# Term rows through memory and a mask turned by a transposing DMA, in a four-layer graph kernel

**Profiler page.** One profiled execution on the slowest core, in us unless ns is written; L12 is line 12 of the kernel. 1 busy time (PEld: TensorE's weight loads), 2 busy tenths in 40 slices (PEclk: granted clock), 3 DMA queues, 4 the chain that ended last, 5 costly groups with the idle time before them and its releaser, 6 DMA issues.

```text
span 1291.8 us, 26291 instructions
## 1 busy us (share of the span) xinstructions
PE 1243.9 (96%) x8278; PEld 1026.0 (79%) x8278; DVE 982.3 (76%) x3896; ACT 1018.5 (79%) x2785; POOL 921.7 (71%) x1870
## 2 busy tenths in 40 slices
PE   6899999999999999999999999999999999999987
PEld 5677888787888888888888888888888887787775
DVE  2477787877877788888777878777888877787774
ACT  2588888887888888888888888888888888878842
POOL 4576777777787777778777877877877678676631
PEclk8999999999999999999999999999999999999999
DMA  6001111101111101111110011110011120000000
GB/s 207 2 26 34 34 42 34 30 21 42 42 42 42 34 18 33 42 42 42 42 42 20 23 42 42 42 42 26 10 33 42 33 67 20 23 26 18 18 33 25
DMA packets 43579, 47.84 MB, mean 37 GB/s; under 512 B 11184, under 2 KB 38960, under 8 KB 43440
## 3 DMA queue, kind: packets, MB, share of 16 engines
q1 hardware_dynamic: 41856, 44.44, 11.8%
q10 hardware_dynamic: 1584, 1.71, 0.5%
HBM read 37.62 MB, written 8.52 MB: 36 GB/s over the span
## 4 chain that ended last, share of the span: by engine, by line
PE 66%; ACT 11%; DVE 10%; POOL 9%; issue 2%; SPq 1%; DMA 1%; DVEq 0%; POOLq 0%
PE ps L545 11%; PE ps L557 9%; PE ps L607 8%; PE ps L564 7%; PE ps L649 7%; PE ps L661 5%; PE ps L670 4%; PE ps L620 4%; ACT z L773 4%; PE ps L585 3%; DVE z L843 3%; PE ps L636 3%; POOL val L496 2%; PE ps L599 2%; ACT z L697 2%; POOL z L474 2%
## 5 line engine op out<-in xcount | busy, mean ns | idle before, releaser
L474 POOL TENSOR_SCALAR z<-z,rec 128x256 f32<-128x256 f32 x768 | 362.5, 492 | 142.6 <-DVE rec L920 127.7
L773 ACT ACTIVATE z<-z,neg_max 128x256 f32<-128x256 f32 x512 | 253.9, 501 | 31.1 <-DVE neg_max L909 30.8
L545 PE MATMUL ps<-ident,z 128*128 128x128 f32 x1792 | 237.5, 274 | 8.8 <-POOL z L519 5.4
L545 PEld LDWEIGHTS ps<-ident,z 128*128 128x128 f32 x1792 | 204.2, 141 | 34.6 <-issue 10.0
L909 DVE CUSTOM_DVE_ANT_0 z<-ps,mask_n 128x256 f32<-128x256 f32 x512 | 185.3, 418 | 41.7 <-PE ps L620 37.3
L697 ACT ACTIVATE z<-z,cols 128x256 f32<-128x256 f32 x320 | 137.8, 499 | 23.4 <-DVE neg_max L850 23.2
L843 DVE CUSTOM_DVE_ANT_0 z<-pT,mask_t 128x256 f32<-128x256 f32 x256 | 147.9, 635 | 1.4 <-DMA pT<-passing 1.4
L761 ACT ACTIVATE pT<-ps 128x1024 f32<-128x1024 f32 x128 | 129.7, 1017 | 23.0 <-PE ps L636 12.1
L519 POOL TENSOR_SCALAR z<-z,neg_max 128x256 f32<-128x256 f32 x128 | 65.4, 521 | 89.8 <-ACT z L697 89.6
L564 PE MATMUL ps<-val,pT 128*128 128x259 f32 x512 | 124.8, 388 | 3.2 <-ACT pT L790 2.9
L767 ACT ACTIVATE z<-z,neg_max 128x256 f32<-128x256 f32 x256 | 126.7, 500 | 0.3
(11 more groups left out here) (87 smaller groups left out, 2606.4 us busy)
## 6 DMA issues: line engine op xcount, KB each, us to landing
pT<-passing SPq DMA_DIRECT2D x32, 512.0 KB, 4.4
x_in<-in_x SPq DMA_DIRECT2D x32, 256.0 KB, 5.1
qkT<-in_adj SPq DMA_DIRECT2D x32, 256.0 KB, 2.7
out<-x_run SPq DMA_DIRECT2D x32, 256.0 KB, 4.0
w_sb<-in_L_gnn_W SPq DMA_DIRECT2D x3, 256.0 KB, 8.0
w_sb<-in_L_gnn_W SPq DMA_DIRECT2D x1, 512.0 KB, 7.7
passing<-cols SPq DMA_DIRECT2D x32, 4.0 KB, 2.0
pT<-in_L_gnn_a ACTq DMA_DIRECT2D x2, 128.0 KB, 4.9
```

The source lines that it names most:

```text
L474: made = op.tensor_scalar(z[s][:, h % 4, t, :], z[s][:, h % 4, t, :], factor(h, t), 0.0, ALU.mult, ALU.add)
L545: done = tr(halves(b)[:, m, t * P:(t + 1) * P], z[s][:, h % 4, t, m * P:(m + 1) * P], ident[:])
L773: made = fn(z[s][:, h % 4, t, :], z[s][:, h % 4, t, :], ACT.Exp, scale=-1.0, bias=neg_max1[s][:, h, t:t + 1], accum_out=sum1[s][:, h, t:t ...
```

**Old kernel.**

| | before |
|---|---|
| time, median of 3 runs (lowest to highest) | 1290.32 us (1289.22 to 1290.39) |
| the profiled execution's own time | 1293.55 us |
| its span in the profile | 1291.8 us |
| PE busy | 1243.9 us (96%), 8278 instructions |
| PEld busy | 1026.0 us (79%) |
| DVE busy | 982.3 us (76%) |
| ACT busy | 1018.5 us (79%) |
| POOL busy | 921.7 us (71%) |
| mask step of a score stage on DVE, 128x256: median from PSUM, from SBUF | 421 ns, 620 ns |
| ACT copy of the turned mask (`mtE`), median | 592 ns, 32 times |

**Computes.**

```python
# layer 0; layer 2 has the same form twice (4 heads, then 1), layer 3 once, without a projection
Wh = h @ W
s_i = Wh @ a[:256, 0]; s_j = Wh @ a[256:, 0]
e = leaky(s_i[:, :, None] + s_j[:, None, :])
e = where(adj > 0, e, -9e15)
attention = softmax(e, axis=1)
h_prime = leaky(attention @ Wh)
# layer 1: attention with 8 heads, softmax(q @ k.T / sqrt(32)) under the same mask
```

**Modification.** The three single rows (`rw0`, `rw3`, `rw4`) and their banks of PSUM go. SyncE writes each term's 256 values to memory (`wr0`, `wr3`, `wr4`) and reads them back to all 128 partitions (`br0`, `br3`, `br4`), into the same part of `pT` that layer 2 uses. The mask is turned by two transposing DMAs of each graph (`mtd`) on the same queue, and `mt`, `mtE` and the 16-bit identity go. The planned times of all steps, and so the order on each engine, are new; the spare transposes on TensorE (`SPARE_TURNS`) are set at other steps, 284 in place of 150.

```diff
-        START = (0.0, 38.38, 77.3, 115.92, 154.1, 193.01, 231.45, 270.05, 308.72, 347.24, 385.85, 424.45, 463.05,
+        START = (0.0, 37.42, 74.26, 111.3, 148.23, 185.21, 222.18, 259.22, 296.11, 333.1, 370.01, 406.99, 443.9,
...
         SPARE_TURNS = {
-            ("hT0", 0): 50, ("ou0", 1): 9, ("hT1", 0): 9, ("tz0", 0): 9, ("tz1", 0): 3, ("tz2b", 29): 4,
-            ("ou3", 29): 3, ("pj3", 30): 15, ("tz2_0", 31): 6, ("tz3b", 30): 5, ("rw4", 31): 28, ("tz3b", 31): 9,
+            ("hT0", 0): 50, ("hT0", 1): 5, ("ou0", 0): 36, ("hT1", 0): 29, ("tz0", 0): 3, ("tz1", 0): 6,
+            ("pj0", 2): 3, ("tz0", 1): 5, ("wo", 31): 6, ("pj3", 30): 15, ("tz2_1", 31): 32, ("tz2_0", 31): 11,
+            ("tz3b", 28): 10, ("ou4", 28): 4, ("tz2b", 31): 10, ("tz3b", 30): 28, ("tz3b", 31): 31,
         }
...
+            def hand_out(s, nth, heads, src):
+                sp.dma_start(passing[s, nth, 0:N * heads].rearrange("(t p h) -> p t h", p=P, h=heads), src,
+                             allow_slow_non_contiguous=True).then_inc(passed_out[s], 16)
+
+            def take_in(s, nth, heads, g):
+                sp.wait_ge(passed_out[s], passed(("z0", "z2", "z3", "z4")[nth], g))
+                sp.dma_start(terms[s][:, 0:N * heads], passing[s, nth, 0:N * heads].partition_broadcast(P)).then_inc(
+                    passed_in[s], 16)
...
+                elif name == "mtd":
+                    sp.wait_ge(pool_steps[s], at["masks", g])
+                    for r in range(T):
+                        sp.dma_start(mask_t[s][:, :, r * P:(r + 1) * P], mask_n[s][:, r, :], transpose=True).then_inc(
+                            mask_turned[s], 16)
+                elif name == "wr0":
+                    sp.wait_ge(act_steps[s], at["pjE0", g])
+                    hand_out(s, 0, 1, val[s][:, :, D:D + 1])
+                elif name == "br0":
+                    if g >= len(SLOTS):
+                        sp.wait_ge(dve_steps[s], at["z4", g - len(SLOTS)])
...
+                    take_in(s, 0, 1, g)
...
+                elif name == "wr3":
+                    sp.wait_ge(act_steps[s], at["pjE3", g])
+                    hand_out(s, 2, 1, val[s][:, :, D:D + 1])
+                elif name == "br3":
+                    sp.wait_ge(dve_steps[s], at["z2_0", g])
+                    sp.wait_ge(dve_steps[s], at["z2_1", g])
+                    take_in(s, 2, 1, g)
+                elif name == "wr4":
+                    sp.wait_ge(dve_steps[s], at["c4", g])
+                    hand_out(s, 3, 1, cols3[s][:, :, 0:1])
+                elif name == "br4":
+                    sp.wait_ge(dve_steps[s], at["z3", g])
+                    take_in(s, 3, 1, g)
...
-                if name == "mt":
-                    pe.wait_ge(pool_steps[s], at["masks", g])
-                    to = ps[:, b, :].bitcast(bf16)
-                    for t in range(T):
-                        for r in range(T):
-                            done = tr(to[:, t * N + r * P:t * N + (r + 1) * P], mask_n[s][:, r, t * P:(t + 1) * P],
-                                      ident16[:])
...
-                elif name == "rw0":
-                    pe.wait_ge(act_steps[s], at["pjE0", g])
-                    done = spread(b, 0, lambda t: val[s][:, t, D:D + 1])
...
                     if name == "z0":
-                        dve.wait_ge(act_steps[s], at["mtE", g])
+                        dve.wait_ge(mask_turned[s], 16 * T * (g // len(SLOTS) + 1))
...
-                    dve.wait_ge(pe_steps[s], at[turned, g])
-                    scores(s, lambda h: halves(bank(turned, g))[:, 0, :], mask_t[s], (0,),
-                           val[s][:, :, D + 1:D + 2])
+                    dve.wait_ge(passed_in[s], passed(name, g))
+                    scores(s, lambda h: terms[s][:, 0:N], mask_t[s], (0,), val[s][:, :, D + 1:D + 2])
```

More of the change, by code:

```diff
@@ L55, in four_graph_layers @@
         ident = sb("ident", [P, P])
-        ident16 = sb("ident16", [P, P], bf16)
         w0_sb = sb("w0_sb", [P, C, D + 2])
@@ L120, in four_graph_layers @@
         TIMES = {
[28 rows of a table removed]
-        }
-        START = (0.0, 38.38, 77.3, 115.92, 154.1, 193.01, 231.45, 270.05, 308.72, 347.24, 385.85, 424.45, 463.05,
-            501.6, 540.19, 578.74, 617.34, 655.98, 694.51, 733.07, 771.7, 810.23, 848.84, 887.42, 925.9, 964.69,
-            1002.97, 1041.6, 1080.07, 1118.39, 1157.13, 1195.77)
[28 rows of a table added]
+        }
+        START = (0.0, 37.42, 74.26, 111.3, 148.23, 185.21, 222.18, 259.22, 296.11, 333.1, 370.01, 406.99, 443.9,
+            480.87, 517.82, 554.76, 591.69, 628.62, 665.63, 702.57, 739.5, 776.44, 813.43, 850.38, 887.44, 924.39,
+            961.31, 998.3, 1035.26, 1072.35, 1109.31, 1146.49)
         OWN = {
[125 rows of a table removed]
[125 rows of a table added]
         }
         SPARE_TURNS = {
-            ("hT0", 0): 50, ("ou0", 1): 9, ("hT1", 0): 9, ("tz0", 0): 9, ("tz1", 0): 3, ("tz2b", 29): 4,
-            ("ou3", 29): 3, ("pj3", 30): 15, ("tz2_0", 31): 6, ("tz3b", 30): 5, ("rw4", 31): 28, ("tz3b", 31): 9,
[3 rows of a table added]
         }
@@ L287, in four_graph_layers @@
         FILLS = {
-            "mt": ((ONE, "mtE"),), "hT0": ((ONE, "hTE0"),), "hT1": ((ONE, "hTE1"),), "hT2": ((ONE, "hTE2"),),
-            "pj0": ((TWO, "pjE0"),), "rw0": ((ONE, "z0"),), "ou0": ((ONE, "ad0"),),
+            "hT0": ((ONE, "hTE0"),), "hT1": ((ONE, "hTE1"),), "hT2": ((ONE, "hTE2"),),
+            "pj0": ((TWO, "pjE0"),), "ou0": ((ONE, "ad0"),),
             "q": ((ONE, "qE"),), "k": ((ONE, "kE"),), "v": ((ONE, "vE"),),
@@ L297, in four_graph_layers @@
             "pj3": ((TWO, "pjE3"),),
-            "rw3": ((ONE, "z3"),), "tz2b": ((ONE, "ex3"),), "ou3": ((TWO, "ad3"),),
-            "rw4": ((ONE, "z4"),), "tz3b": ((ONE, "ex4"),), "ou4": ((TWO, "ad4"),),
+            "tz2b": ((ONE, "ex3"),), "ou3": ((TWO, "ad3"),),
+            "tz3b": ((ONE, "ex4"),), "ou4": ((TWO, "ad4"),),
         }
@@ L350, in four_graph_layers @@
         adj_loaded, x_loaded, stored = sems("adj_loaded"), sems("x_loaded"), sems("stored")
+        mask_turned = sems("mask_turned")
         passed_out, passed_in = sems("passed_out"), sems("passed_in")
@@ L359, in bank, with passed @@
             return banks[name, g][i]
+        def passed(layer, g):
+            return 16 * (4 * (g // len(SLOTS)) + ("z0", "z2", "z3", "z4").index(layer) + 1)
         def both(name, g):
             return ps[:, bank(name, g):bank(name, g) + 2, :]
-        passing = nc.dram_tensor("passing", [len(SLOTS), N * HEADS2], fp32, kind="Internal").ap()
+        passing = nc.dram_tensor("passing", [len(SLOTS), 4, N * HEADS2], fp32, kind="Internal").ap()
         x_v = x.rearrange("g (t p) d -> g p t d", p=P)
@@ L415, in _ @@
                     load_x(g)
+                elif name == "mtd":
[9 more added lines that the diff above has]
+                        sp.wait_ge(dve_steps[s], at["z4", g - len(SLOTS)])
+                    elif s == SLOTS[-1]:
+                        sp.wait_ge(columns_made, 3)
+                    take_in(s, 0, 1, g)
                 elif name == "wr2":
@@ L418, in _ @@
                     sp.wait_ge(dve_steps[s], at["xv1", g])
-                    sp.dma_start(passing[s].rearrange("(t p h) -> p t h", p=P, h=HEADS2), cols[s][:, :, 0, :]).then_inc(
-                        passed_out[s], 16)
+                    hand_out(s, 1, HEADS2, cols[s][:, :, 0, :])
                 elif name == "br2":
-                    sp.wait_ge(passed_out[s], 16 * (g // len(SLOTS) + 1))
-                    sp.dma_start(terms[s], passing[s].partition_broadcast(P)).then_inc(passed_in[s], 16)
+                    take_in(s, 1, HEADS2, g)
+                elif name == "wr3":
[11 more added lines that the diff above has]
+                    take_in(s, 3, 1, g)
                 elif name == "store":
@@ L439, in _ @@
                              pattern=[[-1, P]], channel_multiplier=1).then_inc(ident_made, 1)
-            pool.wait_ge(ident_made, 2)
-            op.tensor_copy(ident16[:], ident[:]).then_inc(ident_made, 1)
             for s in SLOTS:
@@ L534, in _ @@
             mm, tr = nc.tensor.matmul, nc.tensor.transpose
-            pe.wait_ge(ident_made, 4)
+            pe.wait_ge(ident_made, 3)
             def wait_for_bank(name, g):
@@ L545, in transpose_p @@
                         done = tr(halves(b)[:, m, t * P:(t + 1) * P], z[s][:, h % 4, t, m * P:(m + 1) * P], ident[:])
-                return done
-            def spread(b, i, col):
-                for t in range(T):
-                    done = tr(halves(b)[:, i, t * P:(t + 1) * P], col(t).to_broadcast([P, P]), ident[:])
                 return done
@@ L573, in _ @@
                     tr(ps[:, b, 0:P], ident[:], ident[:])
-                if name == "mt":
-                    pe.wait_ge(pool_steps[s], at["masks", g])
-                    to = ps[:, b, :].bitcast(bf16)
-                    for t in range(T):
-                        for r in range(T):
```

(32 more changed lines are left out.)

**Forecast.** The prediction took TensorE to bound the kernel, busy 299.16 of 300 us in the middle. It summed 1290.3 - 51.6 (transposes removed) + 13 (trips at the ends) = 1252 us, with 1236 to 1285 us holding it 8 times in 10.

**Outcome.** Slower: a run takes 45.4% more time than it did.

| | before | after |
|---|---|---|
| time, median of 4 runs (lowest to highest) | 1290.22 us (1289.22 to 1290.39) | 1875.24 us (1867.74 to 1882.12) |
| span of the profiled execution, granted clock | 1291.8 us, 0.99 | 1880.4 us, 0.86 |
| PE busy, idle | 1243.9, 47.9 us | 1401.8, 478.6 us |
| DVE, ACT, POOL busy | 982.3, 1018.5, 921.7 us | 974.0, 1003.5, 894.6 us |

The ratio is 1.4536, with a 95% interval of 1.4495 to 1.4577. TensorE has 186 matmuls fewer and is busy 158 us longer, and idle ten times as long.

A forecast was written before the change was run, and what follows sets the result against it.

The forecast's parts named there:

- the price of a trip: Trip through memory: about 2.0 + 4.4 = 6.4 us, four a graph in place of one, at most 19 us more.
- In the middle this is mostly hidden.: Middle of the span: with 3.42 of five slots worked on, a graph waits 62 us, and 19 us fit in.
- The gain: TensorE: taking out the transposes that spread a term and those of the mask saves 51.6 us, 1.6 us a graph.
- VectorE's price: VectorE: 192 mask steps go from 421 ns (PSUM) to 620 ns (SBUF), at most 38 us more, off the path.
- The ends: First graph and last two: extra trips aren't hidden there, some 12 to 15 us, put into the sum as 13 us.
- The rival: Queue and TensorE order: late rows or masks delay all behind, 3.8 us a period, 123 us, giving 1361 us; slower 0.18.
- The likeliest case: Whole kernel: 1252 us expected, faster than the 1290.3 us before; chance of faster 0.77.

**Why the prediction was wrong.**

**The main cause.** The change writes each term's 256 values as separate pieces of 4 bytes, side by side in memory. Such a write landed after 8.6 us, where a write of as many pieces of 16 bytes took 2.0 us before. Every graph makes three of them, each between the step that makes a term and a score stage on VectorE that waits for it, with a read of 5.0 us behind. With the same 4-byte pieces put 16 bytes apart, a write landed in 2.1 to 2.5 us and the kernel took 1349.9 us in place of 1875.2, though its reads move four times the bytes and VectorE picks out every fourth value: 525 of the 585 us were the packed 4-byte form. Writing 16 bytes for each node gave the same, 1350.8 us.

**The step that failed: the price of a trip.** The prediction took 2.0 + 4.4 = 6.4 us for a trip through memory, from a write of 16-byte pieces and its read, and carried it over to writes with pieces of 4 bytes, without a reason why these should land as soon. A trip came to 8.6 + 5.0 = 13.6 us. Against the 2.1 + 4.4 us of the run with spread pieces that is 7.1 us more, 682 us for 96 trips. The 525 us that were measured are about three quarters of that; how they divide between the trips themselves, the clock and the reads of layer 2, which also went from 6.5 to 4.4 us, was not taken apart.

**"In the middle this is mostly hidden."** The prediction said that five graphs in flight leave enough slack for the longer trips. For trips of 6.5 us they nearly did: with the spread pieces a graph took 38.1 us in the middle, 37.8 before. But that is no gain. TensorE was idle 24 of 775 us there, 5 before, about 1 us more for each graph, which is as much as the transposes taken away were worth. For trips of 13.6 us TensorE was idle 190 of 775 us and a graph took 53.9 us. An average of free slots says nothing of when a stage stands next in a fixed list. The new order plans the score stage 6.3 us behind the term in layer 0 (294.64 against 288.39), 5.6 us in layer 3 and 12.4 us in the last stage, each less than a trip of 13.6 us. A row that comes later than planned stops VectorE, and with it the graphs whose steps stand behind it: VectorE waited 641 us for rows from memory, 130 us with the spread pieces. In one such wait of the changed kernel the row came 13.6 us after its term, the score stage blocked the step that another graph's matmuls needed, and TensorE stood idle for 6.2 us.

**The clock.** It wasn't in the sum. TensorE's mean granted clock was 1.00 of full speed in the middle of the kernel before and 0.86 there in the changed one, a mix of its two levels, 2.4 and 1.2 GHz. After the 6.2 us of idling just named it stood at 0.50 for 6.8 us, and eight matmuls took 3.43 us there where they had taken 1.89 us. With the same 8092 matmuls TensorE was busy 1401.8 us in the changed kernel, at a mean clock of 0.86, and 1246.1 us with the spread pieces, at 0.99. So the difference of 532 us between these two spans is 377 us of idle TensorE and 156 us of slower TensorE.

**The gain was too large.** The prediction counted 51.6 us for the transposes, the sum of their groups. Such a sum counts each instruction in full, while matmuls overlap. In the timeline of the kernel before (start us, us) the next matmul starts 0.21 to 0.27 us after a group whose time reads 0.38 to 0.43 us:

```profile
519.17 0.39 PE L579 MATMUL ps<-ident,mask_n 128*128 128x128 bf16 x4
519.39 1.92 PE L545 MATMUL ps<-ident,z 128*128 128x128 f32 x16
521.15 0.38 PE L551 MATMUL ps<-ident,val 128*128 128x128 f32 x2
521.36 1.89 PE L661 MATMUL ps<-pT,qkT 128*128 128x256 f32 x8
...
530.24 0.43 PE L551 MATMUL ps<-ident,cols 128*128 128x128 f32 x2
530.51 1.04 PE L545 MATMUL ps<-ident,z 128*128 128x128 f32 x8
```

By the median distance to the next start, 0.27 us for the 96 pairs and 0.22 us for the 32 masks, they were worth 33 us. The prediction also put the spare transposes at nothing: there are 134 more of them, 273 ns each. With the spread pieces TensorE was busy 1246.1 us, no less than the 1243.9 us before. What the spare ones cost or save in time no run shows.

**VectorE's price was misread, without harm.** The rows of the kernel before give 421 ns for a mask step from PSUM and 620 ns from SBUF, and the prediction allowed VectorE up to 38 us more for that. The 620 ns belong to layer 2, whose values lie 16 bytes apart. In the changed kernel the 64 mask steps of the last stage read packed rows from SBUF and took 428 ns in the mean; with the values 16 bytes apart they took 615 ns. VectorE was busy 974.0 us in the changed kernel, not more than the 982.3 us before.

**The ends, and what is left.** The prediction allowed 13 us for both ends. With the single rows made on TensorE again, right behind their terms, in the new order, the kernel took 1342.1 us. It had no trip of a single row and took 37.7 us for a graph in the middle, as before. The store of its 5th graph came only 4 us later than before, but from the 24th store to the end it took 288 us where the kernel before took 243. So nearly all of its loss is in the last eight graphs, where the five slots drain. With the spread pieces the first five graphs cost 21 us more, the last eight 30 us more, and the 19 between them 6 us. That the new order causes the slower drain is argued, not shown: the run without single trips also has the spare transposes of the new order and rows in places chosen for it, and no run had the old order with trips. The transposing DMAs are cleared: with spread pieces and the mask back on TensorE the kernel took 1352.9 us, and with packed pieces and the mask back 1884.0 us.

**The rival had half of the mechanism and the wrong size.** It said that a late row or mask holds up the one queue of transfers, and that the fixed order on TensorE passes the delay on; slower as a whole was given 18%. Late rows did hold up a fixed order, but first that of VectorE. The queue was seldom the reason for a late write: before 56 of the 64 writes of layers 0 and 3 SyncE was itself waiting for the term. Its price, 1361 us with trips of 6.4 us, is near the 1350 us measured where the trips are that short, but by luck: it has each graph take 3.8 us more before the gain, and there a graph in the middle took 0.3 us more, while most of the loss was at the ends. The likeliest case, 1252 us, wasn't reached even with short trips.

The Trainium skill, "DMA: Bandwidth & Descriptors", section "Specifications", says that the DMA engine reads, modifies and writes back below 512 bytes a transfer. Taken by size alone it puts all of these writes in one class, 4 bytes packed, 4 bytes spread and 16 bytes. Here they differ: 4 bytes landed in 2.1 to 2.5 us at a distance of 16 bytes and in 8.6 us side by side. So the distance decides, and not the size alone. No run shows what happens to the packed pieces between sending and landing.

**What to carry to other kernels.**

A transfer is priced by a row of the same form: as many pieces, of the same size, at the same distance in memory; total bytes are no guide. Before a fixed order gets a step that waits for a transfer, compare the transfer's measured time with the distance that the order leaves for it; what is over that distance can be paid on every pass, and again in the clock when TensorE runs dry. The same holds for a compute step: what reads its values 16 bytes apart is no price for one that reads them packed. And a group's busy time on TensorE is no price for taking it out: take the distance from its start to the next one's.

**What the runs showed of the hardware.**

- Writes of 256 pieces of 4 bytes from SBUF to memory landed in 8.6 us packed, with transposing DMAs on the queue and without, and in 2.1 to 2.5 us at 16 bytes' distance. In both forms the last piece had left 1.1 us after the issue. Other distances weren't tried.
- Transfers around the packed writes landed later too: the transposing DMAs in 4.3 us against 2.7 us with the spread writes, and the reads of 512 KB to all partitions in 6.5 us against 4.4 us. Why a read is slower behind a packed write wasn't tested.
- A transposing DMA of 128 x 256 values of 16 bits within SBUF lands in 2.3 to 2.7 us where no packed write is near, and two for each graph cost nothing that could be measured (1349.9 us with them, 1352.9 us with the mask on TensorE). The Trainium skill, "Advanced Engine Details and Errata", section "X-Bar Transpose (TRN2)", says that such a DMA is as fast as a regular one. No run has a regular one of the same 64 KB within SBUF; the nearest are the stores of 256 KB to memory, 2.2 us where the transposing DMAs took 2.3 to 2.4 us, which neither bears it out nor speaks against it.
- A mask step of 128x256 on VectorE with its row from SBUF took 428 ns when the row's values were packed and 615 ns when they lay 16 bytes apart; with a packed row from PSUM it took 420 ns.
